# A gated recurrence in 512 steps: counted wait thresholds, seeds in two parts, output transposes in two steps, an aligned loop head

### What does this kernel compute?

```python
ys = cond * scale                                # scale = 1/sqrt(256)
d = rsqrt(einsum('bi,io->bo', ys*ys, w0*w0) + 1e-8)
x2 = x + einsum('bsi,io->bso', x * ys[:, None, :], w0) * d[:, None, :]
xp = einsum('ntd,dh->nth', x2, Wx) + b
h = cond                                         # 512 serial steps:
h = tanh(xp[:, t] + h @ Wh)                      # hs[:, t] = h
out = x2 + hs
```

### What was edited?

PE's loop keeps the count that a step waits for in a register of its own, raised by one after each step, in place of a sum formed for each wait. Each seed is made in two parts: steps 0 to 13 of the next 16 after steps 12 and 13 of the running turn, steps 14 and 15 after steps 0 and 1 of the next. TensorE waits for them behind the recurrence of steps 13, 14, 1 and 2, and streams 256 zeros there instead of 512. The two output transposes stand behind steps 7 and 8 instead of both behind step 7.

```diff
@@ -22,11 +22,16 @@
 
 FILL = 512
 
+SEED_FILL = 256
+
 
 X_TRANSPOSE = 0
 LINEAR = (5, 6)
-OUT_TRANSPOSE = 7
+OUT_TRANSPOSE = (7, 8)
 INPUT = (9, 10)
+
+
+LATE = 2
 
 LOAD_AT = 2
 STORE_AT = 10
@@ -39,8 +44,9 @@
     N = B * L
     SLOTS = L // 2
     assert HALVES == 2 and D == HALVES * P and T == BLOCKS * L and BLOCKS >= 4 and N <= P
-    assert X_TRANSPOSE < LOAD_AT < LINEAR[0] and LINEAR[-1] < OUT_TRANSPOSE < HL < INPUT[0] and INPUT[-1] < L - 2
-    assert OUT_TRANSPOSE < STORE_AT
+    EARLY = SLOTS - LATE // 2
+    assert X_TRANSPOSE < LOAD_AT < LINEAR[0] and LINEAR[-1] < OUT_TRANSPOSE[0] and INPUT[-1] < L - 3
+    assert OUT_TRANSPOSE[-1] <= HL < INPUT[0] and OUT_TRANSPOSE[-1] < STORE_AT
 
     ctx = ExitStack()
     with ctx:
@@ -121,6 +127,7 @@
         z_ready = [sem("z0_ready"), sem("z1_ready")]
         h_ready = [sem("h0_ready"), sem("h1_ready")]
         z_seeded = [sem("z_even_seeded"), sem("z_odd_seeded")]
+        z_last_seeded = [sem("z_even_last_seeded"), sem("z_odd_last_seeded")]
         x_loaded = sem("x_loaded")
         xs_ready = sem("xs_ready")
         x_t_ready = sem("x_t_ready")
@@ -139,8 +146,8 @@
 
 
 
-        def turns(engine, first, step):
-            return nc.Fori(first, first + BLOCKS * step, step, engines=(engine.engine,))
+        def turns(engine, first, step, **where):
+            return nc.Fori(first, first + BLOCKS * step, step, engines=(engine.engine,), **where)
 
         def token_rows(dram, t0):
             return dram[:, bass.ds(t0, L), :]
@@ -214,11 +221,9 @@
                                                x_rows[:, slot, half * P:(half + 1) * P], ident[0:N, 0:N])
                 last.then_inc(x_transposed, 1)
 
-            def transpose_out():
-                for half in range(HALVES):
-                    last = nc.tensor.transpose(out_ps[:, half * P:(half + 1) * P],
-                                               sum_t[:, half].rearrange("p b t -> p (b t)"), ident[:])
-                last.then_inc(out_transposed, 1)
+            def transpose_out(half):
+                return nc.tensor.transpose(out_ps[:, half * P:(half + 1) * P],
+                                           sum_t[:, half].rearrange("p b t -> p (b t)"), ident[:])
 
             def by_tiles(dst, weights, half, moving, **flags):
                 for q in range(QUADS):
@@ -249,8 +254,6 @@
                                            ident[0:B, 0:B])
             last.then_inc(cond_transposed, 1)
             stream_zeros(512)
-            pe.wait_ge(x_first_loaded, DMA)
-            transpose_x(1)
             pe.wait_ge(ys_sq_ready, 1)
             pe.wait_ge(w0_sq_ready, HALVES)
             for half in range(HALVES):
@@ -258,6 +261,8 @@
                     last = by_tiles(energy_ps[:, half * B:(half + 1) * B], w0_sq[:, k], half, ys_sq[:, k],
                                     start=(k == 0), stop=(k == HALVES - 1))
             last.then_inc(energy_summed, 1)
+            pe.wait_ge(x_first_loaded, DMA)
+            transpose_x(1)
             pe.wait_ge(w0_loaded, DMA)
             pe.wait_ge(xs_ready, L)
             for half, k in PIECES:
@@ -285,30 +290,39 @@
             ORDERS = ([(0, 0), (0, 1), (1, 0), (1, 1)], [(0, 0), (1, 0), (0, 1), (1, 1)])
 
 
-            def recurrence(turn, s):
+
+            h_due = pe.alloc_register("h_due")
+            pe.reg_mov(h_due, 1)
+
+            def recurrence(s):
                 before = B * ((s - 1) % L)
                 at = B * (s // 2)
                 waited = set()
                 for k, half in ORDERS[s % 2]:
                     if k not in waited:
-                        pe.wait_ge(h_ready[k], turn + s if s else turn)
+                        pe.wait_ge(h_ready[k], h_due)
                         waited.add(k)
                     last = by_tiles(z_columns(s % 2, half, at, at + B), wh_sb[:, k], half,
                                     h_t[:, k, before:before + B], start=False, stop=True, skip_group_check=True)
                     if k == HALVES - 1:
                         last.then_inc(z_ready[half], 1)
-
-            with turns(pe, 1, L) as turn:
+                pe.reg_add(h_due, h_due, 1)
+
+            pe.wait_ge(z_seeded[0], 1)
+
+            with turns(pe, 1, L, head_slot={pe.engine: 0}) as turn:
                 for s in range(L):
-
-                    if s < 2:
-                        pe.wait_ge(z_seeded[s], turn)
-                    recurrence(turn, s)
+                    recurrence(s)
 
                     if s == X_TRANSPOSE:
+
+                        pe.wait_ge(z_seeded[1], turn)
                         pe.wait_ge(x_loaded, turn + (DMA - 1))
                         stream_zeros(HALVES * N)
                         transpose_x(0)
+                    elif s in (1, 2):
+                        pe.wait_ge(z_last_seeded[(s - 1) % 2], turn + (L - 1))
+                        stream_zeros(SEED_FILL)
                     elif s in LINEAR:
                         half = LINEAR.index(s)
                         if half == 0:
@@ -326,15 +340,25 @@
                             last = piece_of_product(input_ps, wx_sb, x2_next, half, k)
                         if half == HALVES - 1:
                             last.then_inc(input_summed, 1)
-                    elif s == OUT_TRANSPOSE:
-                        pe.wait_ge(sum_ready, turn + (HL - 1))
-                        stream_zeros(HALVES * N)
-                        transpose_out()
+                    elif s in OUT_TRANSPOSE:
+                        half = OUT_TRANSPOSE.index(s)
+                        if half == 0:
+                            pe.wait_ge(sum_ready, turn + (HL - 1))
+                            stream_zeros(N)
+                        last = transpose_out(half)
+                        if half == HALVES - 1:
+                            last.then_inc(out_transposed, 1)
+                    elif s in (L - 3, L - 2):
+
+                        pe.wait_ge(z_seeded[(s - 1) % 2], turn + L)
+                        stream_zeros(SEED_FILL)
                     else:
                         stream_zeros(FILL)
 
             pe.wait_ge(sum_ready, HL * (2 * BLOCKS + 1))
-            transpose_out()
+            for half in range(HALVES):
+                last = transpose_out(half)
+            last.then_inc(out_transposed, 1)
 
         @block_ctx.vector
         def _(dve):
@@ -369,13 +393,14 @@
                     last = nc.vector.tensor_tensor(sum_t[:, half, :, lo:hi], x2_now[:, half, :, lo:hi], h, ALU.add)
                 last.then_inc(sum_ready, HL)
 
-            def seed(parity, count):
-                src = input_ps[:, 0:HALVES * N].rearrange("p (h b u v) -> p v h u b", h=HALVES, b=B, v=2)[:, parity]
+            def seed(parity, lo, hi):
+                src = input_ps[:, 0:HALVES * N].rearrange("p (h b u v) -> p v h u b", h=HALVES, b=B, v=2)
                 banks = z_all[:, parity * HALVES * BANK:(parity + 1) * HALVES * BANK]
                 dst = banks.rearrange("p (h c) -> p h c", h=HALVES)[:, :, 0:SLOTS * B]\
                     .rearrange("p h (u b) -> p h u b", b=B)
-                every = bias_t[:].rearrange("p (h u b) -> p h u b", u=1, b=1).broadcast_to([P, HALVES, SLOTS, B])
-                nc.vector.tensor_tensor(dst, src, every, ALU.add).then_inc(z_seeded[parity], count)
+                every = bias_t[:].rearrange("p (h u b) -> p h u b", u=1, b=1)\
+                    .broadcast_to([P, HALVES, hi - lo, B])
+                return nc.vector.tensor_tensor(dst[:, :, lo:hi], src[:, parity, :, lo:hi], every, ALU.add)
 
             def copy_out(n):
                 dve.wait_ge(out_transposed, n)
@@ -396,10 +421,10 @@
                                       cond_ps[:, half * B:(half + 1) * B]).then_inc(h_ready[half], 1)
             dve.wait_ge(w0_loaded, DMA)
             nc.vector.tensor_tensor(w0_sq[:, 0], w0_sb[:, 0], w0_sb[:, 0], ALU.mult).then_inc(w0_sq_ready, 1)
-            take_x(1)
             dve.wait_ge(energy_summed, 1)
             nc.vector.tensor_scalar(energy[:].rearrange("p h b -> p (h b)"), energy_ps, EPS, None,
                                     ALU.add).then_inc(energy_ready, 1)
+            take_x(1)
             dve.wait_ge(lin_summed, 1)
             dve.wait_ge(demod_ready, 1)
             for half in range(HALVES):
@@ -410,7 +435,7 @@
             dve.wait_ge(bias_loaded, DMA)
             dve.wait_ge(input_summed, 1)
             for parity in range(2):
-                seed(parity, 1)
+                seed(parity, 0, EARLY).then_inc(z_seeded[parity], 1)
             dve.wait_ge(lin_first_ready, HALVES)
             dve.wait_ge(x_t_ready, L)
             nc.vector.tensor_tensor(x2_next[:], lin_t[:], x_t[:], ALU.add).then_inc(x2_ready, L)
@@ -418,8 +443,11 @@
             dve.wait_ge(out_cleared, 3)
             keep_x2(0, HL)
 
-
             with turns(dve, 0, 1) as i:
+
+                for parity in range(2):
+                    states_written(i * L + parity + 2)
```

(12 more changed lines are left out.)

### What did one profiled run look like?

How to read it: one execution, slowest core, us unless ns; L and a number is a source line. 1 busy time by engine, 2 the same in 40 slices (tenths; PEclk the granted TensorE clock), 3 DMA queues, 4 the chain that set the end, 5 groups by cost and what they waited for, 6 DMA issues and landing times.

```text
span 369.3 us, 41741 instructions
## 1 busy us (share of the span) xinstructions
PE 354.0 (96%) x19103; PEld 237.9 (64%) x19103; DVE 96.4 (26%) x434; ACT 155.3 (42%) x1027; POOL 2.7 (1%) x12
## 2 busy tenths in 40 slices
PE   6989999999999999999999999999999999999995
PEld 4667666666666666666666666666666666666663
DVE  2302312322331331232232223223223312312321
ACT  2223444444444444444444444444444444444442
POOL 2000000000000000000000000000000000000000
PEclk9999999999999999999999999999999999999998
DMA  3000000000000000000000000000000000000000
GB/s 102 11 4 8 15 14 9 12 14 14 7 14 14 8 13 14 13 8 14 14 7 14 14 8 14 14 12 9 14 14 7 14 14 8 14 14 14 7 7 14
DMA packets 5523, 5.16 MB, mean 14 GB/s; under 512 B 584, under 2 KB 5516, under 8 KB 5516
## 3 DMA queue, kind: packets, MB, share of 16 engines
q1 hardware_dynamic: 4700, 4.27, 4.0%
q10 hardware_dynamic: 816, 0.79, 0.6%
HBM read 2.95 MB, written 2.10 MB: 14 GB/s over the span
## 4 chain that ended last, share of the span: by engine, by line
PE 94%; issue 2%; DMA 1%; DVE 1%; POOLq 0%; ACT 0%; SPq 0%; DVEq 0%
PE z_all L226 59%; PE idle_ps L207 20%; PE lin_ps L226 5%; PE input_ps L226 5%; PE rows_ps L219 3%; PE rows_ps L213 3%; DMA x_rows<-in_x_dram 1%; POOLq L46 0%; ACT h_t L466 0%; DVE out_rows L382 0%; SPq L158 0%; DVE sum_t L369 0%; DVE z_all L378 0%; DVE xs_t L352 0%; DVE lin_t L407 0%
## 5 line engine op out<-in xcount | busy, mean ns | idle before, releaser
L226 PEld LDWEIGHTS z_all<-h_t,wh_sb 128*32 128x32 f32 x16384 | 197.1, 112 | 117.4 <-ACT h_t L466 88.7
L226 PE MATMUL z_all<-h_t,wh_sb 128*32 128x4 f32 x16384 | 241.0, 178 | 7.9 <-issue 2.4
L466 ACT ACTIVATE h_t<-z_all 128x4 f32<-128x4 f32 x1024 | 153.4, 174 | 207.2 <-PE z_all L226 206.7
L207 PE MATMUL idle_ps<-zeros 128*32 128x512 bf16 (+1 forms) x389 | 139.8, 360 | 0.0
L378 DVE TENSOR_TENSOR z_all<-input_ps,bias_t 128x64 f32<-128x64 f32 x66 | 15.2, 232 | 140.6 <-ACT h_t L466 139.4
L207 PEld LDWEIGHTS idle_ps<-zeros 128*32 128x32 bf16 x389 | 39.4, 101 | 0.0
L357 DVE TENSOR_TENSOR lin_t<-lin_ps,demod 128x128 f32<-128x128 f32 x32 | 9.3, 291 | 107.4 <-PE lin_ps L226 107.4
L226 PE MATMUL lin_ps<-xs_t,w_sb 128*32 128x64 f32 x1056 | 28.7, 228 | 0.0
L226 PE MATMUL input_ps<-x_next,wx_sb 128*32 128x64 f32 x1024 | 26.7, 223 | 0.0
L369 DVE TENSOR_TENSOR sum_t<-x_now,h_t 128x32 f32<-128x32 f32 x130 | 21.3, 203 | 5.2 <-issue 5.1
L226 PEld LDWEIGHTS lin_ps<-xs_t,w_sb 128*32 128x32 f32 x1056 | 19.8, 114 | 0.1
(11 more groups left out here) (34 smaller groups left out, 12.6 us busy)
## 6 DMA issues: line engine op xcount, KB each, us to landing
x_rows<-in_x_dram SPq DMA_DIRECT2D x33, 64.0 KB
out_dram<-out_rows SPq DMA_DIRECT2D x32, 64.0 KB
w_sb<-in_L_cond_weight_dram ACTq DMA_DIRECT2D x1, 256.0 KB, 2.9
wx_sb<-in_L_cond_Wx_dram ACTq DMA_DIRECT2D x1, 256.0 KB, 3.1
wh_sb<-in_L_cond_Wh_dram ACTq DMA_DIRECT2D x1, 256.0 KB, 3.0
cond_rows<-in_cond_dram SPq DMA_DIRECT2D x1, 4.0 KB
bias_t<-in_L_cond_b_dram SPq DMA_DIRECT2D x1, 1.0 KB, 3.3
```

Source lines behind the costliest of these rows:

```text
L207: nc.tensor.matmul(idle_ps[0:Q, 0:n], zeros[:, 0:Q], zeros[:, 0:n], start=True, stop=True, tile_position=(0, 0))
L226: last = nc.tensor.matmul(dst[Q * q:Q * (q + 1), :], weights[:, at:at + Q], moving, tile_position=(0, Q * q), **flags)
L466: nc.scalar.activation(h_t[:, half, B * s:B * (s + 1)], z_columns(s % 2, half, at, at + B), ACT.Tanh).then_inc(h_ready[half], 1)
```

### What were the times without the change?

| | |
|---|---|
| median of 3 runs | 371.53 us (370.78 to 372.49) |
| profiled execution | 371.14 us, span 369.3 us |
| mean granted TensorE clock | 0.997 |
| TensorE matmuls busy | 354.0 us (96%) |
| TensorE weight loads busy | 237.9 us (64%) |
| ScalarE busy | 155.3 us (42%) |
| VectorE busy | 96.4 us (26%) |
| weight load of z_all waiting for ScalarE's h_t | 88.7 us, 318 times |
| weight load of z_all waiting for VectorE's seed (as the profile infers) | 11.6 us, 31 times |
| matmul of z_all, idle put down to issue (all in the first turn) | 2.4 us, 3 times |
| late steps, first weight load to the filler's | step 0: 191.34 - 191.09 = 0.25 us; step 8: 185.96 - 185.71 = 0.25 us |

### What did the forecast say?

The prediction took the TensorE, ScalarE, TensorE chain of 512 serial steps to set the pace. Gains of 4.2, 1.6, 0.4 and 0.2 us sum to 6.4 of 371.5 us: 365.0 us, range 360.5 to 369.0.

### Did it help?

New time over old: 1.1591, so slower.

The changed kernel takes 431.06 us (median of 4 runs, 427.5 to 432.38) against 371.17 us before: ratio 1.1591, 95% interval 1.1512 to 1.167. It is 16% slower, far outside the predicted range.

The account below looks back on a forecast made before the run.

Parts of the forecast that it names:

- the price of the shorter filler: Steps 13, 14, 1 and 2: seeds' new waits end about 0.45 us into a step, so with shorter filler cost nothing.
- The rival: Less filler at steps 13, 14, 1, 2 and 8 halves the clock around each loop edge: about 396 us; slower 0.09.
- Splitting the output transposes: Steps 7 and 8: moving half of the transposes into step 8 saves about 0.13 us per turn, 4.2 us.
- Loop edge: Step 15 to step 0: one wait fewer and an aligned head save 0.05 us per turn, 1.6 us.
- Seed waits and the counted register: In the loop's steps: seed waits end before the next state arrives and cost nothing; the counted register is priced at zero.
- Prologue and end: Before the loop, energy ahead of x gives about 0.4 us; the last turn ends 0.2 us sooner.

### Why was the prediction wrong?

**The main cause.** The change halves the filler, the zeros that TensorE streams between two steps, behind steps 13, 14, 1 and 2, from 512 columns to 256. That cost the TensorE clock. Put alone into the kernel before, these four thinner fillers made it 442.52 us in one run, at a mean granted clock of 0.581; the kernel before took 372.89 us beside it, at a clock of 0.997 in its profile. Put back to 512 with all the rest of the change kept, they made it 369.62 us (median of six executions, of which two took 383.36 and 394.43 us), for 431.06 us as changed. At half clock (1.2 of 2.4 GHz) the 512-column filler takes 0.59 us for 0.38, a step on average 13.38 / 16 = 0.84 us for 0.68, and a turn of 16 steps 13.38 us for 10.84.

The Trainium skill, page "TensorE: Matmul & The Clock Gate", section "Part 1: The HAM clock gate (the "warmup" mystery)", says that half rate is the state by default and that recent work of the engine releases it. The trace agrees: the kernel starts at half clock, 0.59 us a filler, and the clock fell between a step 0 of 0.43 us and a step 1 of 0.61 us, right behind two thinned steps. It fell so again and again: in the changed kernel 13 of 14 spells at full clock ended within 1.6 us behind the start of a step 0, and with the four thin fillers moved to steps 3, 4, 11 and 12 of the kernel before all three falls came at step 5. By the profile the matmuls of these two kernels are 96 to 97% busy, with no gap between them above 0.13 us in the loop.

**The step that failed** is the price of the shorter filler. The prediction said that with it the seeds' new waits cost nothing, and its sum has no term for the clock; that the thinner steps lower the granted clock was named as a rival, with a chance of 9%. The filler is no idle time to be had for nothing: the shorter filler alone cost 442.52 - 372.89 = 69.6 us, through the clock that the full filler holds. Nothing in the trace of before showed how much of it could go, so a chance near a half would have been honest.

**The rival's price was too low as well**, 396 us for 431. Its cost per step was right (0.17 us, measured 0.84 - 0.68 = 0.16). Its reach was not: it counted six steps a turn at half clock, with the clock back at full for the others. By the granted clock the changed kernel was at full clock in 14 spells of about 3 to 7 us, with about 10 to 44 us at half clock between them, and of the 161 fillers of 512 columns seen, 133, or 83%, ran at half clock. A turn at half clock takes 13.38 - 10.84 = 2.54 us more, so 0.83 x 32 turns x 2.54 us = 67 us is a rough price, for 60 us measured. It is too high, in part because the kernel before starts at half clock too: both kernels reach their third turn level, at 39.16 and 39.18 us, and from there to the end of the profile the changed one takes 390.9 us for 330.1.

**Splitting the output transposes: right.** The forecast was 0.13 us a turn, 4.2 us. With the split alone put into the kernel before, step 8 starts 0.65 us after step 7 instead of 0.78, the turn takes 10.71 us instead of 10.84, and the kernel 369.49 us (ratio 0.9909, 0.9879 to 0.9939, which is 2.3 to 4.5 us).

**Loop edge: no gain.** The forecast was 0.05 us a turn for an aligned head and one wait less. Step 15 to step 0 takes 0.75 us as before. Step 0 to step 1, which took 191.79 - 191.12 = 0.67 us, takes 0.75 with the changed loop at full clock: the filler ahead of the x transposes starts 0.33 us into the step, for 0.25 before. The wait for the odd seed stands there now, behind the recurrence, beside the wait for x that stood there before; which instruction takes the 0.08 us was not tried. So the changed loop with full filler has turns of 10.78 us, where the kernel before with the split alone has 10.71.

**Seed waits and the counted register: right, at zero.** The seed's wait ended 127.58 - 127.13 = 0.45 us into step 13 at full clock, as forecast, and steps 13 and 14 kept 0.63 and 0.70 us. No step got shorter by the register.

**Prologue and end: no gain.** The forecast was 0.4 us and 0.2 us. The power on GpSimd (the rsqrt that gives d) did come sooner and the linear product's scaling started at 7.10 us for 8.19. The first step did not follow, as the timeline of the changed kernel shows (last filler of the prologue, the first seeds on VectorE, the first step's weight load, with the idle time before it in brackets):

```profile
8.82 0.42 PE L214 MATMUL idle_ps<-zeros 128*32 128x256 bf16 x1
9.21 0.35 DVE L403 TENSOR_TENSOR z_all<-input_ps,bias_t 128x56 f32<-128x56 f32 x2 [1.75 <-PE input_ps L231]
...
10.11 0.53 PEld L231 LDWEIGHTS z_all<-h_t,wh_sb 128*32 128x32 f32 x32 [1.25 <-issue]
```

The seeds end at 9.56 us, 0.52 us sooner than before, but step 0 starts at 10.12 us, for 10.00: about half a microsecond went into the engine's own issue. Only the loop's entry stands there, with the new aligned head. The three other profiled kernels with this loop show the same 1.25 us, and the four without it 0.64 us, put down to the seed; that the head costs it is still argued, not shown. At the end the last sum starts 425.88 - 425.39 = 0.49 us after the last tanh, where the kernel before took 365.10 - 364.77 = 0.33 us, seed included: the last seed left the path and nothing was won.

**Together:** with the clock kept, as in four of six executions, the time is 0.9911 of the time before (0.9876 to 0.9946), about what the split alone gives (0.9909). The other parts add no gain that these runs can measure.

### What carries over to other kernels?

Filler on TensorE was not free to cut here: before taking it from a latency-bound loop, run the kernel with only the thinner filler and look at the granted clock. At full clock 512 zeros behind a late wait cost 0.01 us in a step, and the change that left half of them out in four of 16 steps came out 60 us slower. Price a lost clock by whole turns, since it did not come back at the next dense step.

### What did the hardware show?

- The clock was lost with TensorE 97% busy by the profile: busy time alone did not tell whether it would hold.
- Coming up took very different times: lasting full clock from 34.0 us before, from 37.3 us with the output transposes split and nothing else, from 97.5 us in one execution of the changed kernel with 512 zeros, from 148 us in one with 384 zeros.
- The kernel before with 256 zeros at steps 3, 4, 11 and 12 lost the clock (426.56 and 454.74 us), like that with 256 zeros at steps 13, 14, 1 and 2 (442.52 us). The spells at full clock were longer there, the first some 40 us, where the changed kernel had about 3 to 7 us; one profile each, so this is no more than a hint.
- In these profiles the granted clock reads 1.00 until its first change on record: in the changed kernel with 512 zeros all 40 slices read nine, while fillers took 0.59 us for the first 96 us. The same page of the Trainium skill, section "Seeing it yourself", warns that the clock events of a trace are not fully reliable, and the trace agrees; the duration of a known matmul is the check.
